# Second batch's token-plus-attention sum made once and centred by a product, with reordered waits, loads and filler products, in a one-core tower kernel

## The chip, the cores and the metric

One core of one Trainium2 chip runs the kernel. The time is the device time of a run in microseconds (us); the profile is one execution of the same program, with a time and a span of its own. PE is the matrix engine, with PEld for its weight loads, DVE the vector engine, ACT the scalar engine, POOL GpSimd, and SP the engine that here only issues transfers.

## The reference

Two images (batches), 1024 tokens of 64 features each. Three stages follow one another:

```python
h = tok(x)                      # patches of 16, DFT, one matrix: 2 x 1024 x 64
n = layernorm(h)
xi, res = split(n @ W_in)       # 128 + 128
u = silu(causal_conv4(xi) + conv_b)
dl, Bm, Cm = split(u @ W_x)     # 16, 64, 64
delta = softplus(dl @ W_dt + b_dt)
y = selective_scan(u, delta, -exp(A_log), Bm, Cm, D)
h = h + (y * silu(res)) @ W_out            # z in the kernel
n = layernorm(h)
f = relu(n @ Wi.T + bi)
for l in range(2):              # route: one of 16 experts per group of 32 tokens
    f = relu(f @ Ws[l] + bs[l] + f @ Wr[l, e].T + br[l, e] + f)
out = h + f @ Wo.T + bo
```

## The kernel before

It is one hand-ordered program: at the end of each engine's block stands a list of calls (`swish(1)`, `first_in(1)`, ...), and that list is the order of the engine's queue. Engines are joined by semaphores alone. Everything is computed feature-major, 128 partitions by 1024 tokens, in two halves `c` of 512; `b` is the batch. Each of the four PSUM pairs `ps[b][p]` holds two halves.

The first layernorm, the convolution and `u` come first; then the scan. It is exact with only the first of 64 states on nearly all tokens plus the last 8 tokens (`ends_*`), when a flag says so; the `general` loops are branched over. For each batch DVE runs `first_in`, `steps_sum`, `weighted`, `decayed`, `sums`, `first_out`, `first_state` and `gated`, fed by ACT (`softplus`, `decay`, `rdecay`) and PE. PE then makes z, tokens plus attention: `z_opened(b)` adds the tokens by an identity (`c_ii`), `z_closed(b)` adds the states by `wout`. z is wanted twice: centred for the second layernorm, and turned to token rows (`rows_of_z`) for the sum at the end (`residual`, where DVE adds `bo`). Batch 0 copies z on DVE (`z_copied(0)`) and centres the copy by the matrix `c_kc` (`centered2`). Batch 1 computes the centred z a second time from tokens and states, with centred matrices (`zc_opened`, `zc_closed` with `wout[:, 1]`), and copies z only for the rows. The layernorm goes on with `square2` (ACT), `variance2` (PE), `rstd2` (ACT), `norm2` (DVE).

The expert stage runs per batch and half: `ffn_in` (PE), `relu_in` (ACT), then twice `ffn_layer` (PE: 4 bias products from `bparts`, then 16 products of 32 tokens each with the weights `wsel` of their group), `relu` (ACT) and `ffn_turn` (PE transposes), a copy, and at the end `ffn_out` and `out_rows`. Batch 0's expert stage runs beside batch 1's scan.

`wsel` is filled by 64 transfers of 128 KB inside the chip, one for each group of 32 tokens; groups 0 to 31 belong to batch 0. SP issues the even groups and POOL the odd ones, in order, as soon as the last of the summed experts is copied. `keep_warm(n, bank)` issues n products of zeros whose result nobody reads.

Of the kernel before, what the change touches and what calls it, by code (L numbers as in the profile page):

```python
# [12 lines left out]
DM = 64  # L13
DI = 128
# [4 lines left out]
NG = 64  # L19
# [16 lines left out]
def tower(nc, x, tok_w, w_in, conv_k, conv_b, w_x, w_dt, b_dt, a_log, d_par, w_out,  # L36
# [5 lines left out]
    with ctx:  # L42
# [31 lines left out]
        wout = sb("wout", [DI, 2, DM])  # L74
        wmean = sb("wmean", [DI, 1])
# [147 lines left out]
        def _(sp):  # L223
# [28 lines left out]
            even = list(range(0, NG, 2))  # L252
            load_experts(0)
            sp.wait_ge(ld["s_rid"], 16)
            picked = routes(even[0:4])
            for k in range(1, 4):
                load_experts(k)
                if k < 3:
                    picked.update(routes(even[4 * k:4 * k + 4]))
# [3 lines left out]
            picked.update(routes(even[12:32]))  # L263
# [13 lines left out]
        def _(pool):  # L277
# [6 lines left out]
            odd = list(range(1, NG, 2))  # L284
            load("s_rid", rid[:, :], route.rearrange("(a n) -> a n", a=1))
            pool.wait_ge(ld["s_rid"], 16)
            picked = routes(odd[0:12])
# [9 lines left out]
            load("s_attv", wout[:, 0, :], w_out)  # L297
# [33 lines left out]
            picked.update(routes(odd[12:16]))  # L331
# [3 lines left out]
            picked.update(routes(odd[16:32]))  # L335
            pool.wait_ge(s_exv, 2)
            pool.wait_ge(s_exa, 6)
            for g in odd:
# [3 lines left out]
        def _(act):  # L342
# [137 lines left out]

            def relu_in(b, c):
# [47 lines left out]
            softplus(1, 0)  # L529
            decay(1, 1)  # L530
            square2(0)
            decay(1, 0)
            rdecay(1, 1)
            rstd2(0)
            end_decay(1)
            rdecay(1, 0)
            ends_copied(1)
            relu_in(0, 0)
            relu_in(0, 1)
            relu(0, 0, 0)  # L540
# [16 lines left out]
        def _(pe):  # L557
# [91 lines left out]
            def delta(b, c):  # L649

                pe.wait_ge(s_prep, 1)
                pe.wait_ge(s_u, 2 * b + 2)
# [47 lines left out]
            def with_states(b, to, w):  # L700

                for c in range(2):
                    pe.wait_ge(s_yg, at(b, c))
                    last = mm(to[64 * c:64 * c + 64, :], wout[:, w, :], half(slot(b, K1), c), start=False, stop=True,  # L704
# [42 lines left out]
            def ffn_in(b):  # L747
                pe.wait_ge(s_xn2, b + 1)
                if b == 0:
                    pe.wait_ge(s_rsc, 1)  # L750
                for c in range(2):
                    rows = slice(64 * c, 64 * c + 64)
                    mm(half(ps[b][1], c), wiT[rows, :], half(slot(b, K2), 0)[rows, :], start=True, stop=True).then_inc(s_wi, 1)

            def ffn_layer(b, c, l):


                if l == 0:
# [11 lines left out]
                if l == 0 and b == 1 and c == 1:  # L770
                    pe.wait_ge(s_zc, 2)
                for i in range(4):
                    mm(to[:, 128 * i:128 * i + 128], onehott[:, g0 + per * i:g0 + per * i + per, :], bparts[:, l, :],  # L773
                       start=i == 0, stop=False, skip_group_check=True)
# [99 lines left out]
            centered2()  # L874
            rows_of_z(0)
            first_out(1)
            variance2(0)
            ends_in_out(1)
            ffn_in(0)
            lanes = lanes_of(1)  # L880
            ffn_layer(0, 0, 0)
            ffn_layer(0, 1, 0)
            ffn_turn(0, 0, 0)
            ffn_turn(0, 1, 0)
            general(1, lanes)
            ffn_layer(0, 0, 1)
            ffn_layer(0, 1, 1)
            zc_opened()
            zc_closed()
            ffn_turn(0, 0, 1)  # L890
            z_closed(1)
            variance2(1)
            ffn_turn(0, 1, 1)
            ffn_out(0, 0)
            ffn_out(0, 1)
            ffn_in(1)
            rows_of_z(1)
# [12 lines left out]
        def _(dve):  # L910
# [229 lines left out]
            def z_copied(b):  # L1140
                dve.wait_ge(s_zr, b + 1)
                v.tensor_copy(half(cr[b], 0), z_of(b)).then_inc(s_zc, 1)
# [159 lines left out]
```

## Time and profile before

| | us |
|---|---|
| median of 3 runs (lowest, highest) | 106.6 (106.47, 107.25) |
| the profiled execution's own time | 105.91 |
| its span | 104.1 |
| busy in the span: PE, DVE, ACT | 88.3, 58.6, 53.3 |
| mean granted PE clock, share of full speed | 0.984 |

The 1.8 us between the profiled execution's time and its span lie ahead of the first and behind the last instruction. Busy shares are means over stages with different limits, so the stretches have to be read one by one; the rows are further down.

### The profile page before, as it was taken

To read this page: it belongs to the slowest core of one execution; us is meant where nothing else is said; L and a number is where in the kernel's file an instruction comes from. 1 tells how busy PE (TensorE), PEld (TensorE's weight loads), DVE (VectorE), ACT (ScalarE), POOL (GpSimd) and SP (SyncE) were. 2 spreads that over 40 slices of the span, in tenths; PEclk is the share of its full clock that TensorE was granted. 3 is DMA by queue.
4 is the path that set the end of the run, shared out by engine and by line. 5 is a ranking of instruction groups with operands and counts; after the bars stand their busy time and mean duration, and the time that the engine had idled before them with its cause. 6 is when DMAs were issued, how large, how long until landed. Compare 5 with 4: busy or idle time off the path is not lost.

```text
span 104.1 us, 1958 instructions
## 1 busy us (share of the span) xinstructions
PE 88.3 (85%) x608; PEld 46.6 (45%) x609; DVE 58.6 (56%) x120; ACT 53.3 (51%) x86; POOL 41.2 (40%) x65
## 2 busy tenths in 40 slices
PE   5989674957799999979998897984888999899990
PEld 2364322413353556453642432541666537477670
DVE  2007011062891599999668769999989008325160
ACT  0403011045709995794988997689226425332400
POOL 3000199782399997000039999985000000000000
PEclk9999999999999999999999999999669999999999
DMA  1999999999999990000009999999866450310004
GB/s 35 194 200 195 207 186 193 223 238 192 298 286 213 179 164 11 0 0 0 3 13 295 320 317 314 315 323 318 278 209 206 134 202 0 84 26 0 6 0 101
DMA packets 19977, 16.87 MB, mean 162 GB/s; under 512 B 5771, under 2 KB 18766, under 8 KB 19966
## 3 DMA queue, kind: packets, MB, share of 16 engines
q1 hardware_dynamic: 16198, 11.02, 46.8%
q0 software_dynamic: 2016, 4.88, 15.7%
q10 hardware_dynamic: 1752, 0.84, 4.8%
q8 instruction: 5, 0.08, 0.4%
q14 instruction: 6, 0.05, 0.2%
HBM read 7.82 MB, written 0.52 MB: 80 GB/s over the span
## 4 chain that ended last, share of the span: by engine, by line
PE 38%; DMA 18%; SPq 17%; DVE 9%; ACT 8%; issue 6%; ACTq 0%; DVEq 0%
SPq L267 15%; DMA xs<-in_x 13%; PE ps L778 7%; DMA wsel<-wexp 5%; PE ps L797 4%; PE ps L634 4%; PE ps L582 4%; PE ps L773 3%; PE ps L787 2%; DVE tok L977 2%; PE ps L622 2%; PE ps L616 2%; DVE xs L1008 2%; PE ps L653 2%; PE ps L704 2%
## 5 line engine op out<-in xcount | busy, mean ns | idle before, releaser
L339 POOL DMA_DIRECT2D wsel<-wexp x32 | 17.2, 539 | 13.4 <-ACT wexp L385 12.7
L582 PE MATMUL ps<-xs,weff 128*128 128x512 f32 x32 | 14.5, 597 | 3.0 <-DMA xs<-in_x 3.0
L316 POOL TENSOR_TENSOR wrn<-wrn,wsh 128x512 f32<-128x512 f32 x8 | 12.1, 1508 | 1.6 <-DMA wrn<-in_L_ffn_Wr 1.0
L582 PEld LDWEIGHTS ps<-xs,weff 128*128 128x128 f32 x32 | 5.8, 190 | 10.0 <-issue 10.0
L488 ACT ACTIVATE xs<-ps 128x512 f32<-128x512 f32 x8 | 4.8, 598 | 10.2 <-PE ps L778 10.2
L778 PE MATMUL ps<-wsel,xs 128*32 128x128 f32 x256 | 9.7, 298 | 0.0
L392 ACT ACTIVATE tok<-ps 64x512 f32<-64x512 f32 x4 | 4.1, 1018 | 10.7 <-PE ps L582 10.7
L827 PE MATMUL ps<-warm 128*128 128x512 bf16 x25 | 8.2, 479 | 1.4 <-DVE warm L921 1.2
L977 DVE COPY tok<-ps 64x512 f32<-64x512 f32 (+2 forms) x5 | 3.2, 688 | 9.7 <-PE ps L582 9.7
L634 PE MATMUL ps<-xn,w_conv 64*128 64x512 f32 x32 | 7.4, 600 | 0.5 <-DVE xn L988 0.5
L778 PEld LDWEIGHTS ps<-wsel,xs 128*32 128x32 f32 x256 | 7.3, 119 | 1.0 <-issue 0.2
L1147 DVE COPY xs<-ps 128x512 f32<-128x512 f32 x6 | 4.1, 690 | 5.6 <-PE ps L787 5.4
L787 PE MATMUL ps<-cst,xs 128*128 128x128 f32 x32 | 5.2, 285 | 0.4
L821 PEld LDWEIGHTS ps<-cst,wrn 128*128 128x128 f32 x32 | 3.8, 141 | 3.6 <-issue 3.4
L280 POOL DMA_DIRECT2D w_in<-in_L_attn_W_in x2 | 1.1, 539 | 10.8 <-issue 10.8
L827 PEld LDWEIGHTS ps<-warm 128*128 128x128 bf16 x26 | 2.8, 118 | 5.7 <-issue 3.3
L773 PE MATMUL ps<-bparts,onehott 96*128 96x128 bf16 x32 | 3.3, 230 | 2.2 <-ACT xs L484 1.1
L1045 DVE TENSOR_TENSOR_SCAN xs<-onecol,xs 128x512 f32<-128x512 f32 x4 | 5.0, 1238 | 0.0
L634 PEld LDWEIGHTS ps<-xn,w_conv 64*128 64x128 f32 x32 | 3.1, 185 | 3.8 <-issue 3.6
L787 PEld LDWEIGHTS ps<-cst,xs 128*128 128x128 f32 x32 | 3.4, 140 | 3.0 <-issue 1.9
L653 PE MATMUL ps<-u,wdelta 128*128 128x512 f32 x8 | 3.9, 611 | 0.9 <-ACT u L415 0.8
L933 DVE COPY weff<-ps 64x256 f32<-64x256 f32 x2 | 0.9, 428 | 6.7 <-PE ps L572 6.7
(150 smaller groups left out, 171.1 us busy)
## 6 DMA issues: line engine op xcount, KB each, us to landing
wsel<-wexp SPq DMA_DIRECT2D x32, 128.0 KB, 3.2
wsel<-wexp POOLq DMA_DIRECT2D x32, 128.0 KB, 3.9
xs<-in_x SPq DMA_DIRECT2D x7, 512.0 KB, 11.1
wrn<-in_L_ffn_Wr SPq DMA_DIRECT2D x4, 512.0 KB, 10.2
xs<-in_x ACTq DMA_DIRECT2D x1, 512.0 KB, 7.4
out_tokens<-xs SPq DMA_DIRECT2D x4, 128.0 KB, 2.0
taps<-in_L_attn_conv_k POOLq DMA_DIRECT2D x1, 256.0 KB, 9.0
cst<-shape_constants POOLq DMA_DIRECT2D x1, 160.0 KB, 8.9
```

Source lines behind the costliest of these rows:

```text
L267: sp.dma_start(wsel[:, g:g + 1, :, :], wexp[:, bass.ds(picked[g], 1), :, :]).then_inc(s_sel[g // 32][g // 16 % 2], 16)
L316: pool.tensor_tensor(wrn[:, l, e:e + 4, :], wrn[:, l, e:e + 4, :], bc(wsh[:, l:l + 1, :], [HID, 4, HID]), ALU.add).then_inc(s_pre, 1)
L339: pool.dma_start(wsel[:, g:g + 1, :, :], wexp[:, bass.ds(picked[g], 1), :, :]).then_inc(s_selp[g // 32][g // 16 % 2], 16)
L582: last = mm(half(ps[b][0], k), weff[:, q, :, :], xs[:, b, 8 * k:8 * k + 8, V * q:V * q + V], start=q == 0, stop=q == 3)
L634: last = mm(half(ps[b][1], c), w_conv[64 * c:64 * c + 64, k, :], xn[b][64 * c:64 * c + 64, k:k + HL], start=k == KC - 1, stop=k == 0)
L653: mm(half(ps[b][1], c), wdelta[:, :], half(u[b], c), start=True, stop=True).then_inc(s_dz, 1)
L773: mm(to[:, 128 * i:128 * i + 128], onehott[:, g0 + per * i:g0 + per * i + per, :], bparts[:, l, :], start=i == 0, stop=False, skip_group_c ...
L778: last = mm(to[GT * k:GT * k + GT, 128 * i:128 * i + 128], h[:, t:t + GT], wsel[:, g0 + per * i + k, l, :], start=False, stop=True, skip_g ...
L787: last = nc.tensor.transpose(ps[b][1][:, cols], slot(b, K1)[:, cols], ident)
L827: mm(bank, warm[:, 0:128], warm[:, :], start=True, stop=True)
L977: v.tensor_copy(to[:, first:first + src.shape[1], :], src).then_inc(s_tokB, 1)
L1045: v.tensor_tensor_scan(half(w, c), bc(onecol[:, 0:1], [128, HL]), half(w, c), 0.0 if c == 0 else w[:, HL - 1:HL], ALU.mult, ALU.add).then_ ...
```

## The change

Batch 1's z is copied and centred by `c_kc` like batch 0's, and `zc_opened`, `zc_closed`, the centred half of `wout` and DVE's `out_weights` go. Batch 0's copy of z moves from DVE to ACT (behind `softplus(1, 0)`); `rows_of_z` and `residual` of batch 0 move behind batch 0's `ffn_out`, and the two batches' rows get banks of their own. `variance2(0)` and `ends_in_out(1)` go ahead of `first_out(1)` on PE; on ACT `rstd2(0)` goes ahead of `rdecay(1, 1)`, and `relu_in(0, *)` ahead of `rdecay(1, 0)`. The bias products of an expert layer get a function of their own, `ffn_bias`, and are issued before what they used to wait for. `swish` makes the second half of u first, and each `delta` waits for its own half. `keep_warm` gets 6 products more ahead of `tokens(0, 0)` and 6 between it and `tokens(0, 1)`. Of batch 0's 32 groups SP now issues 10 and POOL 22; of batch 1's SP 22 and POOL 10.

```diff
-        wout = sb("wout", [DI, 2, DM])
-        wmean = sb("wmean", [DI, 1])
+        wout = sb("wout", [DI, DM])
...
+        sp_groups = [g for g in range(NG) if (g % 3 == 2) == (g < GB) or g == NG - 2]
+        pool_groups = [g for g in range(NG) if g not in sp_groups]
...
-            for g in even:
+            for g in sp_groups:
...
-            for g in odd:
+            for g in pool_groups:
...
             def swish(b):
-                for c in range(2):
+                for c in (1, 0):
                     act.wait_ge(s_xc, b + 1)
                     act.activation(half(u[b], c), half(ps[b][1], c), ACT.Silu, bias=cb[:, 0:1]).then_inc(s_u, 1)
...
+            def z_copied():
+                act.wait_ge(s_zr, 1)
+                act.activation(half(cr[0], 0), z_of(0), ACT.Copy).then_inc(s_zc, 1)
...
             def delta(b, c):
-                pe.wait_ge(s_u, 2 * b + 2)
+                pe.wait_ge(s_u, back(b, c))
...
             def z_closed(b):
-                with_states(b, z_of(b), 0).then_inc(s_zr, 1)
-
-            def centered2():
-                pe.wait_ge(s_zc, 1)
-                mm(zc_of(0), c_kc, half(cr[0], 0), start=True, stop=True).then_inc(s_z2, 1)
-
-            def zc_opened():
-                pe.wait_ge(s_yt, 2)
-                with_tokens(1, zc_of(1), c_cc)
-
-            def zc_closed():
-                with_states(1, zc_of(1), 1).then_inc(s_z2, 1)
+                with_states(b, z_of(b)).then_inc(s_zr, 1)
+
+            def centered2(b):
+                pe.wait_ge(s_zc, b + 1)
+                mm(zc_of(b), c_kc, half(cr[b], 0), start=True, stop=True).then_inc(s_z2, 1)
...
             def rows_of_z(b):
                 pe.wait_ge(s_zc, b + 1)
-                if b == 0:
-                    pe.wait_ge(s_yt, 1)
-                else:
-                    pe.wait_ge(s_t2c, 2)
-                to = half(ps[0][1], 1)
+                pe.wait_ge(s_t2c, 2)
+                to = half(ps[0][1], b)
...
+            def ffn_bias(b, c, l):
+                pe.wait_ge(s_bparts, 1)
+                pe.wait_ge(s_onehot, 1)
+                if l == 0 and b == 1 and c == 1:
+                    pe.wait_ge(s_zc, 2)
+                per, g0 = 128 // GT, (2 * b + c) * GB // 2
+                for i in range(4):
+                    mm(half(ps[b][0], c)[:, 128 * i:128 * i + 128], onehott[:, g0 + per * i:g0 + per * i + per, :], bparts[:, l, :],
+                       start=i == 0, stop=False, skip_group_check=True)
...
-            keep_warm(10, ps[1][0][:, 0:HL])
+            keep_warm(16, ps[1][0][:, 0:HL])
             tokens(0, 0, range(4))
+            keep_warm(6, ps[1][0][:, 0:HL])
             tokens(0, 1, range(4))
```

Where instructions move, the queues read as follows. First PE behind batch 1's `first_in`: L697 is `z_opened`, L704 `z_closed`, L721 `centered2`, L740 `rows_of_z`, L665 `first_out`, L745 `variance2`, L673 to L676 `ends_in_out`, L753 `ffn_in`, L773 the bias products and L778 the expert products. Before:

```order
L697 MATMUL ps<-tok,cst 64x512 x2
L721 MATMUL ps<-cr,cst 128x512
L740 MATMUL ps<-cst,cr 128x128 x4
L665 MATMUL ps<-u,wx 128x512 x2
L745 MATMUL ps<-xs,cst 128x512
L673 MATMUL ps<-onecol,safe 1x1 x2
L674 MATMUL ps<-u,wx 128x8
L675 MATMUL ps<-u,wx 128x8
L676 MATMUL ps<-wx,u 128x126
L753 MATMUL ps<-xs,wiT 128x512 x2
```

The same place of the changed kernel, whose lines stand some ten further down (L732 `centered2`, L745 `variance2`, L683 to L686 `ends_in_out`, L675 `first_out`, L751 `ffn_in`, L761 `ffn_bias`):

```order
L707 MATMUL ps<-tok,cst 64x512 x2
L732 MATMUL ps<-cr,cst 128x512
L745 MATMUL ps<-xs,cst 128x512
L683 MATMUL ps<-onecol,safe 1x1 x2
L684 MATMUL ps<-u,wx 128x8
L685 MATMUL ps<-u,wx 128x8
L686 MATMUL ps<-wx,u 128x126
L675 MATMUL ps<-u,wx 128x512 x2
L751 MATMUL ps<-xs,wiT 128x512 x2
L761 MATMUL ps<-bparts,onehott 128x128 x8
```

The rows of z have left the place, the variance and the ends stand ahead of the state's output product, and both halves' bias products follow `ffn_in` directly.

Second ACT, from the end of batch 1's softplus to batch 0's `relu_in`: L432 `decay`, L472 `square2`, L437 and L439 `rdecay`, L477 and L479 `rstd2`, L445 to L448 `end_decay`, L398 `ends_copied`, L484 `relu_in`. Before:

```order
L432 ACTIVATE xs<-xs,A 128x512
L472 ACTIVATE xs<-ps 128x512
L432 ACTIVATE xs<-xs,A 128x512
L437 ACTIVATE wrn<-xs,ceps 128x512
L439 ACTIVATE wrn<-wrn 128x512
L477 ACTIVATE xs<-ps,ceps 128x512
L479 ACTIVATE xs<-xs 128x512
L445 ACTIVATE ends<-xs,A 128x8
L447 ACTIVATE ends<-ends,ceps 128x8
L448 ACTIVATE ends<-ends 128x8
L437 ACTIVATE wrn<-xs,ceps 128x512
L439 ACTIVATE wrn<-wrn 128x512
```

The changed kernel there (L488 `z_copied`, L481 and L483 `rstd2`, L441 and L443 `rdecay`, L493 `relu_in`):

```order
L488 ACTIVATE cr<-ps 128x512
L436 ACTIVATE xs<-xs,A 128x512
L476 ACTIVATE xs<-ps 128x512
L436 ACTIVATE xs<-xs,A 128x512
L481 ACTIVATE xs<-ps,ceps 128x512
L483 ACTIVATE xs<-xs 128x512
L441 ACTIVATE wrn<-xs,ceps 128x512
L443 ACTIVATE wrn<-wrn 128x512
L449 ACTIVATE ends<-xs,A 128x8
L451 ACTIVATE ends<-ends,ceps 128x8
L452 ACTIVATE ends<-ends 128x8
L402 ACTIVATE ends<-ps 128x142
```

A copy has come in at the head, and batch 0's `rstd2` has moved ahead of batch 1's first `rdecay`; `relu_in` and the second `rdecay` follow in that order.

Third DVE behind batch 1's `gated` (its last product is L1138): L1142 copies z, L1147 is `ffn_copy`, L1152 `norm2`, L1165 `out_rows`, L1158 `residual`. Before:

```order
L1138 TENSOR_TENSOR xs<-xs,early 128x512 x2
L1142 COPY cr<-ps 128x512
L1147 COPY xs<-ps 128x512 x2
L1152 TENSOR_TENSOR xs<-ps,xs 128x512
L1165 TENSOR_TENSOR xs<-ps,resid 128x256 x2
L1158 TENSOR_TENSOR resid<-ps,bob 128x512
```

Now (L1142 `gated`, L1147 the copy of z, L1152 `ffn_copy`, L1163 `residual`, L1170 `out_rows`, L1157 `norm2`):

```order
L1142 TENSOR_TENSOR xs<-xs,early 128x512 x2
L1147 COPY cr<-ps 128x512
L1152 COPY xs<-ps 128x512 x2
L1163 TENSOR_TENSOR resid<-ps,bob 128x512
L1170 TENSOR_TENSOR xs<-ps,resid 128x256
L1157 TENSOR_TENSOR xs<-ps,xs 128x512
L1163 TENSOR_TENSOR resid<-ps,bob 128x512
L1170 TENSOR_TENSOR xs<-ps,resid 128x256
```

Batch 0's `residual` and first `out_rows` now stand ahead of batch 1's `norm2`.

## Rows read from the trace of the kernel before

**Rows 1.** Timeline of DVE (start, length, line and operation, idle time before it)

```profile
64.02 0.66 DVE L1142 COPY cr<-ps 128x512 f32<-128x512 f32 x1
...
70.30 0.69 DVE L1152 TENSOR_TENSOR xs<-ps,xs 128x512 f32<-128x512 f32 x1 [0.16 <-ACT xs L479]
...
74.11 0.69 DVE L1061 TENSOR_TENSOR cr<-ps,wrn 128x512 f32<-128x512 f32 x1
...
79.21 1.28 DVE L1138 TENSOR_TENSOR xs<-xs,early 128x512 f32<-128x512 f32 x2
```

**Rows 2.** Timeline of ACT, same columns

```profile
56.37 1.27 ACT L415 ACTIVATE u<-ps,cb 128x512 f32<-128x512 f32 x2
...
63.20 0.63 ACT L427 ACTIVATE xs<-xs 128x512 f32<-128x512 f32 x1
...
65.90 0.60 ACT L472 ACTIVATE xs<-ps 128x512 f32<-128x512 f32 x1 [1.04 <-PE ps L721]
...
68.92 0.69 ACT L477 ACTIVATE xs<-ps,ceps 128x512 f32<-128x512 f32 x1 [0.22 <-PE ps L745]
...
90.14 1.27 ACT L484 ACTIVATE xs<-ps,bib 128x512 f32<-128x512 f32 x2 [2.10 <-PE ps L753]
```

**Rows 3.** Timeline of PE around batch 1's scan, same columns

```profile
57.78 1.95 PE L653 MATMUL ps<-u,wdelta 128*128 128x512 f32 x4 [0.82 <-ACT u L415]
...
64.74 1.12 PE L721 MATMUL ps<-cr,cst 128*128 128x512 f32 x2 [0.57 <-DVE cr L1142]
...
66.14 1.88 PE L665 MATMUL ps<-u,wx 128*128 128x512 f32 x4
67.86 1.02 PE L745 MATMUL ps<-xs,cst 128*128 128x512 f32 x2
...
69.45 0.47 PE L676 MATMUL ps<-wx,u 128*128 128x126 f32 x2
71.04 1.13 PE L753 MATMUL ps<-xs,wiT 64*128 64x512 f32 x4 [1.13 <-DVE xs L1152]
...
73.58 1.86 PE L778 MATMUL ps<-wsel,xs 128*32 128x128 f32 x32
```

**Rows 4.** PE, two stretches: its time, busy time and count, then other engines; clock ninth

```profile
70.00:73.30 3.30, 1.16 (x5) 0.37 (x6) 2.92 (x7) 3.20 (x9) 1.72 (x4) 1.00 1.00 317
73.70:77.00 3.30, 2.78 (x48) 2.12 (x49) 3.15 (x11) 0.60 (x1) 0.00 (x0) 0.50 0.72 246
```

**Rows 5.** Timeline of PE in the tail

```profile
84.52 1.08 PE L704 MATMUL ps<-xs,wout 128*64 128x512 f32 x4
...
88.92 1.13 PE L753 MATMUL ps<-xs,wiT 64*128 64x512 f32 x4
...
91.04 0.38 PE L773 MATMUL ps<-bparts,onehott 96*128 96x128 bf16 x4 [0.40 <-issue]
91.35 1.08 PE L778 MATMUL ps<-wsel,xs 128*32 128x128 f32 x32
...
97.82 1.44 PE L787 MATMUL ps<-cst,xs 128*128 128x128 f32 x8
99.26 2.00 PE L797 MATMUL ps<-woT,xs 128*128 128x64 f32 x16
```

**Rows 6.** Chain that ended last: SP's sixteenth transfer of weights, from issue to landing

```profile
70.15 5.57 DMA wsel<-wexp
```

**Rows 7.** POOL's transfers of weights: timeline, and issue to landing

```profile
53.85 13.75 POOL L339 DMA_DIRECT2D wsel<-wexp  x25 [12.70 <-ACT wexp L385]
...
DMA to landing us min/median/max: 2.2/3.9/5.5
```

**Rows 8.** Timeline of PE at the start

```profile
8.02 2.32 PE L827 MATMUL ps<-warm 128*128 128x512 bf16 x10
11.39 3.67 PE L582 MATMUL ps<-xs,weff 128*128 128x512 f32 x8 [1.04 <-DMA xs<-in_x]
17.05 3.67 PE L582 MATMUL ps<-xs,weff 128*128 128x512 f32 x8 [1.99 <-DMA xs<-in_x]
```

More of the change, by code:

```diff
@@ L251, in _ @@
             early_groups, late_groups = list(range(0, GB, 2)), list(range(GB + GB // 2, 2 * GB))
-            even = list(range(0, NG, 2))
             load_experts(0)
             sp.wait_ge(ld["s_rid"], 16)
-            picked = routes(even[0:4])
+            picked = routes(sp_groups[0:4])
             for k in range(1, 4):
@@ L282, in routes @@
                 return {g: pool.value_load(rid[0:1, g:g + 1], min_val=0, max_val=NE - 1) for g in groups}
[L284 removed]
             load("s_rid", rid[:, :], route.rearrange("(a n) -> a n", a=1))
             pool.wait_ge(ld["s_rid"], 16)
[L287 removed]
+            picked = routes(pool_groups[0:12])
             pool.wait_ge(ld["s_x00"], 32)
@@ L532, in _ @@
             decay(1, 0)
+            rstd2(0)
             rdecay(1, 1)
-            rstd2(0)
             end_decay(1)
-            rdecay(1, 0)
             ends_copied(1)
@@ L539, in _ @@
             relu_in(0, 1)
+            rdecay(1, 0)
             relu(0, 0, 0)
@@ L698, in with_tokens, with with_states @@
                        start=True, stop=False, skip_group_check=True)
-            def with_states(b, to, w):
+            def with_states(b, to):
+                pe.wait_ge(ld["s_attv"], 48)
                 for c in range(2):
                     pe.wait_ge(s_yg, at(b, c))
-                    last = mm(to[64 * c:64 * c + 64, :], wout[:, w, :], half(slot(b, K1), c), start=False, stop=True,
+                    last = mm(to[64 * c:64 * c + 64, :], wout[:, :], half(slot(b, K1), c), start=False, stop=True,
                               skip_group_check=True)
@@ L769, in ffn_layer @@
                 to = half(ps[b][0], c)
[L770 to L774, printed above, removed]
                 for i in range(4):
@@ L873, in _ @@
             z_opened(1)
-            centered2()
-            rows_of_z(0)
-            first_out(1)
+            centered2(0)
             variance2(0)
             ends_in_out(1)
+            first_out(1)
             ffn_in(0)
+            ffn_bias(0, 0, 0)
+            ffn_bias(0, 1, 0)
             lanes = lanes_of(1)
@@ L887, in _ @@
             ffn_layer(0, 1, 1)
-            zc_opened()
-            zc_closed()
+            z_closed(1)
             ffn_turn(0, 0, 1)
-            z_closed(1)
+            ffn_turn(0, 1, 1)
+            centered2(1)
+            ffn_out(0, 0)
             variance2(1)
-            ffn_turn(0, 1, 1)
-            ffn_out(0, 0)
             ffn_out(0, 1)
+            rows_of_z(0)
+            rows_of_z(1)
             ffn_in(1)
-            rows_of_z(1)
+            ffn_bias(1, 0, 0)
+            ffn_bias(1, 1, 0)
             ffn_layer(1, 0, 0)
@@ L1138, in gated, with z_copied @@
                     v.tensor_tensor(half(slot(b, K1), c), half(y, c), half(gate[b], c), ALU.mult).then_inc(s_yg, 1)
-            def z_copied(b):
-                dve.wait_ge(s_zr, b + 1)
-                v.tensor_copy(half(cr[b], 0), z_of(b)).then_inc(s_zc, 1)
+            def z_copied():
+                dve.wait_ge(s_zr, 2)
+                v.tensor_copy(half(cr[1], 0), z_of(1)).then_inc(s_zc, 1)
             def ffn_copy(b, c, l):
@@ L1177, in _ @@
             delta_weights()
-            out_weights()
             routes()
@@ L1220, in _ @@
             weighted(1, 0)
-            residual(0)
             decayed(1, 0)
@@ L1240, in _ @@
             gated(1)
-            z_copied(1)
+            z_copied()
             ffn_copy(0, 0, 1)
             ffn_copy(0, 1, 1)
+            residual(0)
+            out_rows(0, 0)
             norm2(1)
-            out_rows(0, 0)
+            residual(1)
             out_rows(0, 1)
-            residual(1)
             ffn_copy(1, 0, 0)
```

33 lines of the change are left out of this document (15 added, 18 removed).

## The prediction

> **What bounds the kernel now.** I read the chain that ended last first. It says that SP's transfers of expert weights and then the expert stage of batch 0 set the middle of the kernel: SP's sixteenth transfer, the last of batch 0's, is issued at 70.15 and lands 5.57 us later [rows 6], at 75.7, and the second half of batch 0's first expert layer waits for it. But that chain names only what came last, so I then read the timelines of DVE, ACT and PE side by side from 56 us on. There a second chain runs level with the first: batch 1's scan. DVE has hardly a pause until the end of `gated` at 79.21 + 1.28 = 80.49 [rows 1], and everything that batch 1 still needs (z, its layernorm, its expert stage) comes behind that. The tail from `ffn_in(1)` at 88.92 on [rows 5] is a chain of small steps across PE, ACT and DVE with nothing beside it. So a gain has to come out of three places: DVE's work ahead of 80.5, the steps from 80.5 to 88.9, and the steps after that. The clock matters in one stretch: PE had 1.16 us of work in the 3.3 us up to 73.3, and in the 3.3 us from 73.7 the granted clock was 0.50, the lower of its two levels [rows 4]; there the 16 expert products took 1.86 us [rows 3] against 1.08 at the full level [rows 5].
>
> **Start.** Ten filler products take 2.32 us, 0.23 each [rows 8]. Six more ahead of `tokens(0, 0)` add 1.4 us to a pause of 1.04 us, at most 0.4 us late; six more behind it go into the pause of 1.99 us before `tokens(0, 1)`, which hangs on a transfer that lands just before 17.05 [rows 8]. What is late ahead of that transfer is lost in it (0.4 + 1.4 is less than 1.99). Both token products ran 3.67 us, so no slow clock is there to be cured. Cost 0, gain 0. `out_weights` on DVE and the order of SP's and POOL's register loads lie in pauses too: 0.
>
> **u's second half first.** The two halves of u end at 56.37 + 1.27 = 57.64, the first of them at 57.00 [rows 2]; `delta` starts at 57.78, 0.14 after both [rows 3]. Waiting for one half it starts at 57.14, so PE is 0.64 us earlier with `first_in` and with batch 0's z. The softplus that DVE's second scan needs is not: ACT works from u to 63.20 + 0.63 = 63.83 [rows 2] in one piece, in the old order. Of the 0.64 only 0.1 to 0.2 reaches DVE. For batch 0 the same swap gives about 0.1, as PE is busy with other products then; I count nothing for it.
>
> **Batch 0's z and layernorm.** z was there at 64.02 at the latest, when DVE began to copy it [rows 1], so with 0.64 gained by 63.4. The copy on ACT starts behind the softplus at 63.85. A copy of this shape from PSUM on ACT is as long as the square, 0.60 [rows 2]: done 64.45, against 64.68 now. `centered2` starts 64.5; from its start to the square was 65.90 - 64.74 = 1.16 [rows 2, 3], so the square runs 65.66 to 66.26. `variance2` now follows at once, at 66.3 and not at 67.86 [rows 3]. From its start to `rstd2` is 68.92 - 67.86 = 1.06, and from there to `norm2` 70.30 - 68.92 = 1.38 [rows 1 to 3]: `norm2` could start at 68.8, 1.5 us earlier. PE then still has the ends (68.88 to 69.92, 1.05) and `first_out` (66.14 to 67.86, 1.72) ahead of `ffn_in` [rows 3]: 66.3 + 0.95 + 1.05 + 1.72 = 70.0, against 71.04. That is 1.0 earlier, and `first_out` is what is late next.
>
> **DVE's chain of batch 1.** Two operations leave it: the copy, 0.66, and batch 0's `residual`, of the same shape as `norm2`, 0.69 [rows 1]. Operations overlap their neighbour's end, so I count 0.6 for each. With the 0.16 that `norm2` waited [rows 1] and the 0.1 of u that makes 1.4 us: `first_out(1, 1)` at 72.7 instead of 74.11, `gated` done at 79.1 instead of 80.49. Cover for it: ACT must deliver `rdecay(1, 0)` in time, which now stands behind `relu_in(0, *)`. `relu_in` starts 90.14 - 88.92 = 1.22 after `ffn_in` [rows 2, 5], at 71.2, and takes 1.27, the two steps of `rdecay` about 0.69 and 0.63, as `rstd2` and the softplus steps of that shape [rows 2], so it is done at 73.8. DVE wants it behind `first_out(1, 1)`, a product of the same 0.69 and three short ones, an estimate of 1.5 us: at 74.2. That leaves 0.4 us: whatever makes `ffn_in(0)` more than 0.4 us later than 70.0 now delays batch 1's scan, which it did not do before.
>
> **Batch 0's expert stage.** Without the bias products in the way the first expert product starts 0.25 behind the first half's `relu_in` (91.35 less 0.31 of bias, against 90.14 + 0.63), at 72.1. The weights: POOL issues one in 13.75 / 25 = 0.55 us, so its 22nd at 53.85 + 21 x 0.55 = 65.4, landed 3.9 (median) to 5.5 us later [rows 7], at 69.3 to 70.9. SP's ten are issued well before its sixteenth. So nothing waits for weights. Batch 1 took 97.82 - 91.35 = 6.5 us from its first expert product to the last turn's start [rows 5]; less three biases, plus about 0.7 for `rdecay` ahead of the `relu`, batch 0 ends its second layer near 78.4, ahead of `gated`. So batch 0's stage gains more than 3 us, all of it cover.
>
> **From `gated` to `ffn_in(1)`.** `z_closed(1)` takes about 1.1 [rows 5] behind 79.1: 80.2. Copy 0.66: 80.9. PE makes two turns meanwhile and takes `centered2` at 81.25; square 82.4 to 83.0; `ffn_out(0, 0)`, half of 2.00 [rows 5], keeps `variance2` until 83.2; `rstd2` 84.25 to 85.6. `norm2` does not start there. In DVE's queue it now stands behind `residual(0)`, which waits for `rows_of_z(0)`, which on PE stands behind `variance2` and `ffn_out(0, 1)`: 83.2 + 0.95 + 1.0 + 0.6 = 85.7. Then `residual` 0.62, `out_rows` half a row's work, about 0.35, and `norm2` 0.69: 87.4. `ffn_in(1)` at 87.4 against 88.92: 1.5 us earlier, 1.4 of it from the scan. So making z once is worth almost nothing by itself: what the two products with centred matrices cost before comes back as copy, product and queue.
>
> **Tail.** Four bias blocks of 0.31 to 0.38 [rows 5] leave the way between `ffn_in(1)` and the last turn. The first two go whole (0.65); the others move into pauses for `relu` and give perhaps 0.2. Bounds 0.35 (the first alone) and 1.4 (all four); I take 0.85, since PE's own work sets the pace for most of it.
>
> **Sum.** 1.5 + 0.85 = 2.35 us off the profiled execution: 105.91 becomes 103.55. The median stands 0.69 above that execution, so 106.6 becomes 104.25. With the bounds of the tail and 0.4 us either way on the waits between engines, this case gives 103.4 to 105.1.
>
> **Rivals.** First: **the clock falls in a new hole.** PE has little to do from 63.3 to 66.3: `centered2` alone. The stretch after which the clock fell to 0.50 for 3.3 us looked much the same, one small step and two pauses [rows 4]. Against it: the pauses of 1.04 and 1.99 at the start, between dense products, were followed by products at full speed [rows 8]. If it falls near 66.3 for 3.3 us, PE loses 1.65 us, `ffn_in(0)` comes at 71.65, `rdecay(1, 0)` passes its 0.4 of slack, and the scan loses 1.25: 105.5.
>
> Second, the slower end: **the same fall, lasting until `ffn_in(0)` is done.** Then `variance2`, the ends, `first_out` and `ffn_in` lose 0.95 + 0.4 + 1.72 + 0.9 = 4.0 us; less 0.4 of slack the scan is 3.6 later than forecast: 107.85. It turns slower than before as soon as `ffn_in(0)`'s result loses 2.75 us, and needs a clock that stays low longer than the one fall the trace shows.
>
> Third: **the weights come late through POOL.** If POOL's 22 transfers land only at about 76, as SP's sixteenth does now, batch 0's second half starts 2.9 late, its second layer ends near 81.3, `z_closed(1)` stands behind it on PE and is 2.1 later: 106.35, the change undone. The rows speak against it: POOL's landing took at most 5.5 us [rows 7], and it would have to take over 7.7. The Trainium skill (DMA: Bandwidth & Descriptors, section SWDGE vs HWDGE vs iDMA) points the other way: plain transfers belong on SP or ACT, whose descriptors hardware makes, and GpSimd is for irregular ones. By that rule moving six of batch 0's loads from SP to POOL is this rival; the trace has POOL's transfers landing in 3.9 us and SP's sixteenth in 5.57, so here it does not bear the rule out.
>
> **How the numbers follow.** Forecast 0.66; clock falls once 0.17; stays low 0.05; weights late 0.06; better than forecast 0.06, at about 103.2 (if `norm2(1)` finds DVE free, it gains up to 1.1 of what `residual` costs). A change of this kernel under 1% (1.07 us) can hardly be told from none, so faster means below 105.5: the forecast, the better case and nearly half of the single fall, 0.79; same 0.14; slower 0.07. The range leaves out the late weights, the lasting fall and the end of the better case: 103.1 to 105.9.
>
> **What would show it.** `delta` of batch 1 0.6 us after `residual`'s product or less; `gated` done near 79.1; `ffn_in(0)` near 70.0, with a clock of 1.00 from 66 to 78; no wait for weights on PE; `norm2(1)` released by DVE's own queue or PE's rows of z and not by ACT; expert products without bias between them. I am wrong if `gated` is not about 1.4 us earlier, if a low clock shows anywhere between 63 and 75, or if the distance from `ffn_in(1)` to the last turn has not shrunk from 8.9 us to about 8.05.

## The result and the profile after

| | before | changed |
|---|---|---|
| median us, ten executions each | 107.48 (106.47 to 109.47) | 103.07 (101.67 to 104.45) |
| ratio, 95% interval | | 0.955 (0.949 to 0.961) |
| profiled execution, its span | 105.91, 104.1 | 101.71, 99.8 |
| granted PE clock, mean | 0.984 | 0.996 |

The change takes 4.2 us off the profiled execution where 2.35 was forecast; the median lies a little under the forecast's range. Executions of one kernel differ, mostly with the clock that they were granted, and every ratio here and below compares only those within 1.5% of their kernel's fastest. At a mean clock of 0.99 or more the kernel before took 105.06 to 105.75 us in all comparisons (median 105.38) and the changed kernel 101.67 to 102.8 (median 102.0), 3.4 us less.

Four stretches between marks that both profiles show, and their forecasts, divide the 4.3 us of span:

| stretch | before | after | difference | forecast |
|---|---|---|---|---|
| start to `centered(1)`, first layernorm of batch 1 | 46.54 | 45.72 | -0.82 | 0 |
| `centered(1)` to end of `gated` | 33.95 | 32.37 | -1.58 | -1.4 |
| end of `gated` to `ffn_in(1)` | 8.43 | 8.12 | -0.31 | -0.1 |
| `ffn_in(1)` to last `ffn_out` | 10.34 | 8.77 | -1.57 | -0.85 |

The chain that ended last, by line, for the changed kernel:

```profile
DMA xs<-in_x 13%; PE ps L780 4%; PE ps L644 4%; PE ps L592 4%; PE ps L799 4%; PE ps L789 3%; PE ps L632 2%; DVE tok L981 2%; PE ps L626 2%; PE ps L745 2%; PE ps L732 2%; PE ps L663 2%; PE ps L669 2%; DVE xs L1012 2%; PE ps L715 2%
```

The transfers of expert weights [rows 6] are gone from it. The start on PE (start, length, line, operation, count, idle time before), to be read against [rows 8]:

```profile
8.09 3.62 PE L829 MATMUL ps<-warm 128*128 128x512 bf16 x16
11.55 3.60 PE L592 MATMUL ps<-xs,weff 128*128 128x512 f32 x8
15.20 1.24 PE L829 MATMUL ps<-warm 128*128 128x512 bf16 x5
16.89 3.67 PE L592 MATMUL ps<-xs,weff 128*128 128x512 f32 x8 [0.45 <-DMA xs<-in_x]
```

The pauses are filled, and the second token product still waits for its transfer. PE in the middle, against [rows 3]:

```profile
56.37 1.95 PE L663 MATMUL ps<-u,wdelta 128*128 128x512 f32 x4 [0.24 <-ACT u L419]
...
65.35 1.12 PE L745 MATMUL ps<-xs,cst 128*128 128x512 f32 x2 [0.69 <-ACT xs L476]
...
67.34 1.88 PE L675 MATMUL ps<-u,wx 128*128 128x512 f32 x4
69.16 1.13 PE L751 MATMUL ps<-xs,wiT 64*128 64x512 f32 x4
70.22 0.62 PE L761 MATMUL ps<-bparts,onehott 96*128 96x128 bf16 x8
71.12 1.95 PE L780 MATMUL ps<-wsel,xs 128*32 128x128 f32 x64 [0.28 <-ACT xs L493]
```

`variance2` (L745) stands ahead of `first_out` (L675), `ffn_in(0)` (L751) follows with no idle time, and the 64 records of a first expert layer (L780) run in one piece: no wait for weights. The same two stretches as in [rows 4]:

```profile
70.00:73.30 3.30, 2.79 (x74) 2.13 (x72) 3.07 (x10) 2.97 (x6) 0.92 (x2) 1.00 0.99 316
73.70:77.00 3.30, 3.21 (x80) 2.79 (x78) 2.85 (x9) 1.87 (x4) 0.00 (x0) 1.00 0.66 221
```

PE has 2.79 us of work in the first instead of 1.16, and the clock in the second is 1.00 instead of 0.50. ACT, against [rows 2]: the copy of z (L488) behind the softplus, and `relu_in(0)` (L493).

```profile
62.91 0.58 ACT L488 ACTIVATE cr<-ps 128x512 f32<-128x512 f32 x1
...
70.38 1.27 ACT L493 ACTIVATE xs<-ps,bib 128x512 f32<-128x512 f32 x2 [0.30 <-PE ps L751]
```

DVE, against [rows 1]: `gated` (L1142), the copy of batch 1's z (L1147), `residual(0)` (L1163), `out_rows` (L1170), `norm2(1)` (L1157).

```profile
76.81 1.28 DVE L1142 TENSOR_TENSOR xs<-xs,early 128x512 f32<-128x512 f32 x2
79.26 0.69 DVE L1147 COPY cr<-ps 128x512 f32<-128x512 f32 x1 [1.17 <-PE ps L715]
...
84.34 0.69 DVE L1163 TENSOR_TENSOR resid<-ps,bob 128x512 f32<-128x512 f32 x1 [3.19 <-PE ps L740]
85.13 0.42 DVE L1170 TENSOR_TENSOR xs<-ps,resid 128x256 f32<-128x256 f32 x1
85.47 0.68 DVE L1157 TENSOR_TENSOR xs<-ps,xs 128x512 f32<-128x512 f32 x1
```

`gated` ends at 78.09. `norm2(1)` has its input when ACT's `rstd2` ends, which is 83.70 + 0.63 = 84.33 by the row below. Why it starts only at 85.47 is in the rows above: `residual(0)` stands ahead of it in the queue and waits 3.19 us for PE's rows of z.

```profile
83.70 0.63 ACT L483 ACTIVATE xs<-xs 128x512 f32<-128x512 f32 x1
```

So 85.47 - 84.33 = 1.14 us go to the order of a queue. The tail on PE, against [rows 5], with two rows ahead of it, eight turns that wait for nothing and the product behind them:

```profile
79.16 1.09 PE L789 MATMUL ps<-cst,xs 128*128 128x128 f32 x8
80.08 1.05 PE L732 MATMUL ps<-cr,cst 128*128 128x512 f32 x2
...
86.21 1.13 PE L751 MATMUL ps<-xs,wiT 64*128 64x512 f32 x4 [1.55 <-DVE xs L1157]
87.27 0.62 PE L761 MATMUL ps<-bparts,onehott 96*128 96x128 bf16 x8
88.17 1.95 PE L780 MATMUL ps<-wsel,xs 128*32 128x128 f32 x64 [0.28 <-ACT xs L493]
90.06 0.65 PE L789 MATMUL ps<-cst,xs 128*128 128x128 f32 x4
90.55 0.39 PE L761 MATMUL ps<-bparts,onehott 96*128 96x128 bf16 x4
90.84 0.66 PE L789 MATMUL ps<-cst,xs 128*128 128x128 f32 x4
91.33 0.39 PE L761 MATMUL ps<-bparts,onehott 96*128 96x128 bf16 x4
91.65 1.96 PE L780 MATMUL ps<-wsel,xs 128*32 128x128 f32 x64
93.54 1.44 PE L789 MATMUL ps<-cst,xs 128*128 128x128 f32 x8
94.98 2.00 PE L799 MATMUL ps<-woT,xs 128*128 128x64 f32 x16
```

From `ffn_in` to the first expert product it is 1.96 instead of 2.43, and from there to the last turn (93.54) 5.37 instead of 6.47.

### The profile page after: what moved, and what is told of

It reads as the page before. It is cut to its first block, busy times and chain, and to the rows that moved or that the text cites. A ratio compares the mean times of both kernels' runs of the same rounds, so it can differ in the third digit from the quotient of the medians.

```text
span 99.8 us, 1971 instructions
## 1 busy us (share of the span) xinstructions
PE 87.8 (88%) x614; PEld 47.9 (48%) x615; DVE 57.9 (58%) x116; ACT 53.5 (54%) x87; POOL 40.8 (41%) x65
## 4 chain that ended last, share of the span: by engine, by line
PE 36%; ACT 22%; DVE 16%; DMA 13%; issue 6%; SPq 3%; DVEq 0%; ACTq 0%
DMA xs<-in_x 13%; PE ps L780 4%; PE ps L644 4%; PE ps L592 4%; PE ps L799 4%; PE ps L789 3%; PE ps L632 2%; DVE tok L981 2%; PE ps L626 2%; PE ps L745 2%; PE ps L732 2%; PE ps L663 2%; PE ps L669 2%; DVE xs L1012 2%; PE ps L715 2%
## 5 line engine op out<-in xcount | busy, mean ns | idle before, releaser
L320 POOL TENSOR_TENSOR wrn<-wrn,wsh 128x512 f32<-128x512 f32 x8 | 11.8, 1478 | 1.1 <-DMA wrn<-in_L_ffn_Wr 0.5
L829 PE MATMUL ps<-warm 128*128 128x512 bf16 x37 | 11.2, 455 | 1.2 <-DVE warm L931 1.2
L780 PE MATMUL ps<-wsel,xs 128*32 128x128 f32 x256 | 7.8, 274 | 0.6 <-ACT xs L493 0.6
L829 PEld LDWEIGHTS ps<-warm 128*128 128x128 bf16 x38 | 4.0, 112 | 7.4 <-issue 3.9
L1152 DVE COPY xs<-ps 128x512 f32<-128x512 f32 x6 | 4.0, 688 | 5.9 <-PE ps L789 5.7
L780 PEld LDWEIGHTS ps<-wsel,xs 128*32 128x32 f32 x256 | 6.7, 110 | 1.3 <-ACT xs L493 0.9
L823 PE MATMUL ps<-cst,wrn 128*128 128x128 f32 x32 | 4.5, 273 | 0.1
L799 PEld LDWEIGHTS ps<-woT,xs 128*128 128x128 f32 x32 | 4.0, 191 | 1.2 <-issue 0.7
```

The costliest lines, as they stand in the source:

```text
L320: pool.tensor_tensor(wrn[:, l, e:e + 4, :], wrn[:, l, e:e + 4, :], bc(wsh[:, l:l + 1, :], [HID, 4, HID]), ALU.add).then_inc(s_pre, 1)
L780: last = mm(to[GT * k:GT * k + GT, 128 * i:128 * i + 128], h[:, t:t + GT], wsel[:, g0 + per * i + k, l, :], start=False, stop=True, skip_g ...
L799: last = mm(to[:, DM * i:DM * i + DM], hv[:, i, :], woT[:, :], start=i == 0, stop=True, skip_group_check=True)
L823: last = nc.tensor.transpose(experts_to(k)[:, 128 * i:128 * i + 128], wrn[:, l, e + i, :], ident)
L829: mm(bank, warm[:, 0:128], warm[:, :], start=True, stop=True)
```

## The experiments

The theory after the result, ahead of these runs: the early bias products are worth the whole 1.57 us of the tail, `norm2(1)`'s place costs 1.1, and the fillers, the division of the weights and batch 0's order are cover that must only not be late. Each rival stands in its expectation. Times below without a ratio are from the profiles, between the marks of the table above.

**1. Bias products back inside the layers** (everything else as changed).

```diff
                 to = half(ps[b][0], c)
+                ffn_bias(b, c, l)
...
-            ffn_bias(0, 0, 0)
-            ffn_bias(0, 1, 0)
```

(and the other six calls likewise)

> The changed kernel with the bias products back inside each expert layer, behind its waits. If the four bias blocks of batch 1 leave the tail whole (8.77 us from ffn_in(1) to ffn_out in the changed kernel, 10.34 before), the tail goes back to 10.3 and batch 0's layers end about 1.6 later, which passes their 1.05 us of slack ahead of z_closed(1) and costs up to 0.5 more: 1.6 to 2.1 us slower than the changed kernel. If the forecast's size was right (only the first two blocks whole), 0.85 us.

Median 104.23, ratio to before 0.978 (0.972 to 0.985). `ffn_in(1)` to last `ffn_out` 10.20 against 8.77, and `gated` to `ffn_in(1)` 8.35 against 8.12: 1.66 in all, as the first rival said. In the tail it is 1.43 of the 1.57. The other 0.14 (10.34 before, 10.20 here) is the place of `rows_of_z(1)`: it stood between `ffn_in(1)` and the bias products, and the change has it ahead of `ffn_in(1)`, a move that the description of the change leaves out. Runs 2, 11 and 12, with the early biases and `rows_of_z(1)` behind `ffn_in(1)`, have tails of 8.90 to 8.91; the changed kernel and its other variants with early biases have 8.76 or 8.77, but for run 7, whose clock fell there.

**2. The same edit alone, on the kernel before**: `ffn_bias` as in the change, its eight calls at the same places of the old list.

```diff
+            def ffn_bias(b, c, l):
...
             ffn_in(0)
+            ffn_bias(0, 0, 0)
+            ffn_bias(0, 1, 0)
```

> The kernel before with the bias products alone moved ahead of what they waited for, as in the changed kernel. If they lay whole on the tail, it shortens from 10.34 to about 8.8 us and the kernel is 1.5 us faster than before; batch 0's second half still waits for its weights, so its blocks give at most 0.4 more. By the forecast's term 0.85 us.

Median 104.41, ratio 0.975 (0.963 to 0.986). The tail is 8.90 (-1.44), and `gated` to `ffn_in(1)` 6.68 instead of 8.43. Its PE:

```profile
73.25 1.08 PE L782 MATMUL ps<-wsel,xs 128*32 128x128 f32 x32 [0.39 <-ACT xs L484]
76.02 1.08 PE L782 MATMUL ps<-wsel,xs 128*32 128x128 f32 x32 [1.69 <-issue]
...
78.62 1.96 PE L782 MATMUL ps<-wsel,xs 128*32 128x128 f32 x64
80.50 1.08 PE L697 MATMUL ps<-tok,cst 128*64 128x512 f32 x4
...
87.35 1.13 PE L753 MATMUL ps<-xs,wiT 64*128 64x512 f32 x4
```

The second half still waits 1.69 us for its weights. But batch 0's layers end at 80.50, level with `gated` (80.67); in the kernel before they ended at 82.07, 1.58 after `gated`, when the products of batch 1's centred z (L697) could start:

```profile
81.06 1.08 PE L778 MATMUL ps<-wsel,xs 128*32 128x128 f32 x32
82.07 1.08 PE L697 MATMUL ps<-tok,cst 128*64 128x512 f32 x4
```

So in the kernel before batch 0's stage held batch 1's z: from the end of these layers to `ffn_in(1)` it is 6.85 us in both, and the 1.57 by which they end earlier arrive whole. Not all of that is the edit's. In the kernel before the second half's first layer ran partly at the low clock, and by its rows (75.96 to 76.47 for a bias block that takes 0.33 at 92.36, 76.47 to 77.78 for products that take 1.01) some 0.5 us is the clock's, an estimate; the clock is 1.00 throughout here. One edit alone takes 3.0 us off the span, 1.9 between the medians.

**3. The old division of the weights** in the changed kernel.

```diff
-        sp_groups = [g for g in range(NG) if (g % 3 == 2) == (g < GB) or g == NG - 2]
+        sp_groups = list(range(0, NG, 2))
```

> The changed kernel with SP loading the even groups and POOL the odd ones again. If batch 0's stage is cover with 1.05 us of slack, SP's sixteenth transfer lands near 75 while the second half's layer wants its weights at 72.1: 2.8 us later there, 1.7 us in the end. If the batch 0 stage had more slack than that, or the weights land earlier because their issue starts earlier, 0.

Median 105.77, ratio 0.991 (0.980 to 1.001): most of the gain is gone. PE at batch 0's first expert layer:

```profile
71.93 1.08 PE L780 MATMUL ps<-wsel,xs 128*32 128x128 f32 x32 [0.28 <-ACT xs L493]
75.64 1.08 PE L780 MATMUL ps<-wsel,xs 128*32 128x128 f32 x32 [2.63 <-issue]
```

The second half waits 2.63 us, the granted clock then reads 0.79 (75 to 78 us) and 0.64 (78 to 81), and `gated` to `ffn_in(1)` grows from 8.12 to 10.76: 2.64 where 1.7 was expected.

**4. The new division alone, on the kernel before** (the counts of the waits follow).

```diff
-            even = list(range(0, NG, 2))
+            even = sp_groups
...
-            odd = list(range(1, NG, 2))
+            odd = pool_groups
```

> The kernel before with the new division of the weights' loads alone. In the kernel before the second half's first layer was ready 0.52 us ahead of its weights, so the wait goes and F, the start of ffn_in(1), comes up to 0.5 us earlier; the low clock and the bias products stay: 0.3 to 0.6 us faster than before. If the weights were what held the middle of the kernel, as its chain says, 2 us or more.

Median 107.02, with no usable ratio: the profiled execution had a low clock in the second token product (5.37 us for 3.67) and from 73 to 80 us. PE did not wait for weights in it. Its one execution at a mean clock of 0.995 took 103.78, some 1.3 less than before's at such a clock. Inconclusive in the median.

**5. u and `delta` in the old order.**

```diff
-                for c in (1, 0):
+                for c in range(2):
...
-                pe.wait_ge(s_u, back(b, c))
+                pe.wait_ge(s_u, 2 * b + 2)
```

> The changed kernel with u's first half first again and both deltas waiting for both halves. If the 0.83 us gained ahead of batch 1's u is mostly a scan of batch 0 that happened to run 1.64 us and not 2.14, this costs about 0.15 in batch 0 and 0.3 in batch 1: 0.4 us. If the swap made the early gain, 0.8 to 1.1 us, with u of batch 1 starting near 56.3 again.

Median 102.61, ratio 0.962 (0.954 to 0.970). `delta(1)` starts 11.22 after `centered(1)` instead of 10.65, so the swap does move it by 0.57; `gated` ends 32.38 after it against 32.37. Nothing arrives. In batch 0 it is worth 0.18 (`delta(0)` starts 10.36 after `centered(0)`, as in the kernel before, and not 10.18).

**6. Batch 0's z copied on DVE again**, and not on ACT.

```diff
             steps_sum(1, 1)
+            z_copied(0)
             steps_sum(1, 0)
```

> The changed kernel with batch 0's copy of z back on DVE between the two halves of steps_sum. If DVE's queue sets batch 1's scan, the copy's 0.6 us shows whole in the distance from centered(1) to the end of gated (32.37 us in the changed kernel, 33.95 before) and in the end: 0.6 us slower. If the chain over ACT (copy, square, rstd2, rdecay) sets it, DVE's copy ends 0.2 us later than ACT's and the cost is 0.2 us or less.

Median 102.77, ratio 0.959 (0.950 to 0.967). `centered(1)` to `gated` 32.82 against 32.37: 0.45 of the 1.58, between the two rivals. The times do not show it: two executions at a clock of 0.994 took 101.83 and 101.96.

**7. Batch 1's z and its centred form made apart again** (`out_weights` and the second half of `wout` back too; all else as changed).

```diff
+            zc_opened()
+            zc_closed()
             z_closed(1)
...
-            centered2(1)
```

> The changed kernel with batch 1's centred z computed a second time from tokens and states, as before, instead of copied and centred by a product. If PE's queue sets the steps from gated to ffn_in(1) (it has work without a pause from 77.6 to 84.7), the square comes earlier but variance2 stands behind products that wait for the later copies: 0.3 to 0.7 us slower. If making z once is what gained there, 1.5 us or more slower; if the copy and the product are the longer way, faster.

Median 103.71, ratio 0.974 (0.966 to 0.982). `gated` to `ffn_in(1)` 8.64 against 8.12. Later, at 88.6, the clock fell in this profile (64 expert records took 3.61 us), so the span is not compared.

**8. `norm2(1)` ahead of batch 0's residual.**

```diff
+            norm2(1)
             residual(0)
             out_rows(0, 0)
-            norm2(1)
             residual(1)
```

> The changed kernel with batch 1's norm2 ahead of batch 0's residual and first out_rows on DVE. If norm2 waits in the changed kernel only for its place in the queue (rstd2 ends 84.33, norm2 starts 85.47), ffn_in(1) comes 1.1 us earlier and so does the end: a ratio to the changed kernel near 0.989. If PE's rows of z or the outputs set that place, less than 0.3 us.

Median 102.76, ratio 0.954 (0.945 to 0.962). Its DVE:

```profile
80.31 1.28 DVE L1142 TENSOR_TENSOR xs<-xs,early 128x512 f32<-128x512 f32 x2
...
87.86 0.69 DVE L1157 TENSOR_TENSOR xs<-ps,xs 128x512 f32<-128x512 f32 x1 [3.22 <-ACT xs L483]
```

`norm2` now follows ACT's `rstd2`; `gated` to `ffn_in(1)` is 7.02, 1.10 less. The span of this execution does not show it, since its start was late (two others, at 0.998 and 1.0, took 101.25 and 101.5):

```profile
6.96 3.17 PE L582 MATMUL ps<-cst,early 72*128 72x64 f32 x16 [1.79 <-DMA early<-in_L_tok_W]
9.93 5.81 PE L829 MATMUL ps<-warm 128*128 128x512 bf16 x16
15.58 3.60 PE L592 MATMUL ps<-xs,weff 128*128 128x512 f32 x8
```

The sixteen fillers take 5.81 us instead of 3.62, and the first token product starts 4.0 us later than in the changed kernel's profile.

**9. Ten fillers ahead and none between**, as before the change.

```diff
-            keep_warm(16, ps[1][0][:, 0:HL])
+            keep_warm(10, ps[1][0][:, 0:HL])
...
-            keep_warm(6, ps[1][0][:, 0:HL])
```

> The changed kernel with 10 filler products ahead of the first token product and none between the two. If the fillers lie in waits for transfers and no clock depends on them, 0 (within 0.3 us). If they keep the clock from falling in the wait of 2 us for the second part of x, some executions show a lower mean clock and the median is 0.5 to 1.5 us slower.

Median 103.06, ratio 0.961 (0.950 to 0.971): the changed kernel's time. Even at a low clock (0.61 and 0.53 from 8 to 12 us) its ten fillers took 4.01 us, and the second token product still waited 1.20 for its transfer.

**10. No fillers at these two places.**

```diff
-            keep_warm(16, ps[1][0][:, 0:HL])
...
-            keep_warm(6, ps[1][0][:, 0:HL])
```

> The changed kernel with no filler product ahead of the first token product or between the two (the 11 at the very start stay). If fillers keep the clock up for the token products, these run at the low clock in some or all executions, 7 us instead of 3.6 each, and the end comes 2 to 5 us later. If fillers only delay them when the clock is low anyway (16 of them took 5.2 to 5.8 us in three profiles and not 3.6), no execution is slower than the changed kernel's and the slowest ones improve: median 0.5 to 1 us faster.

Median 102.22 (102.11 to 102.65), ratio 0.968 (0.956 to 0.980). PE at the start:

```profile
11.92 9.71 PE L592 MATMUL ps<-xs,weff 128*128 128x512 f32 x16 [3.70 <-DMA xs<-in_x]
```

After 3.70 us of idle time the clock is 0.50 and both token products together take 9.71; they end at 21.6 against 20.6. By these two profiles fillers are worth about 1 us where the clock holds; by the times this is not shown, since all four executions (102.11 to 102.65) lie within those of the changed kernel at 0.99 or more, and the slowest is far under its 104.45. Where the clock falls anyway, 22 fillers stand in the way: run 8's second token product starts at 20.31 and ends at 23.9, while run 12, with ten and a clock as low from 8 to 14 us, ends it at 20.9. Neither theory had both halves.

**11. What the others point to, together**: the edits of runs 7, 8 and 9, and on PE, where moved calls leave their old places,

```diff
+            zc_opened()
+            zc_closed()
             ffn_turn(0, 0, 1)
+            z_closed(1)
+            variance2(1)
             ffn_turn(0, 1, 1)
...
             ffn_in(1)
+            rows_of_z(1)
```

> A version from the experiments: the changed kernel with the centred z of batch 1 made a second time, norm2(1) ahead of batch 0's rows on DVE, variance2(1) ahead of both ffn_out on PE, the second rows of z behind ffn_in(1), and 10 fillers ahead of the first token product as before. From the end of gated to ffn_in(1) 8.12 us in the changed kernel, 7.01 with norm2 first, 6.68 in the kernel before with early biases; by the lengths of the products on PE 6.0 to 6.5 here: 1.6 to 2.1 us faster than the changed kernel, span near 98. If the copies on DVE or a clock fall hold it, 1.1 or less, as with norm2 first alone.

Median 100.85 (100.72 to 101.73) against 106.46 of before in the same comparison, ratio 0.958 (0.944 to 0.972). Its profile's span is 98.9, `gated` to `ffn_in(1)` 6.49. Of the 1.63 us gained there 0.9 is left in the span: the start is 0.59 longer, with batch 0's first scan at 2.20 instead of 1.64, and the tail 0.14. Its own executions are the fastest here, against 101.67 and more for the changed kernel. The ratio does not show it, since the executions of before that it divides by took 105.07 to 106.46 here and 106.47 to 107.7 in the first comparison.

**12. The same with z made once** (`z_closed(1)` stands ahead of both turns and `variance2` behind `ffn_out(0, 0)`, as in the change; the centred half of `wout` and `out_weights` go again).

```diff
-            zc_opened()
-            zc_closed()
...
+            centered2(1)
             ffn_out(0, 0)
+            variance2(1)
```

> The kernel of the run with everything together, but with z of batch 1 made once, as in the changed kernel: norm2 of batch 1 ahead of residual of batch 0, the second rows of z behind ffn_in(1), ten fillers ahead and none between. If making z once is worth 0.5 us by itself wherever it stands (so much the changed kernel gained against the one that makes it twice), gated to ffn_in(1) falls below 6.48 us, to about 6.0, and the kernel is half a microsecond faster than the one with everything together. If instead the gain came only because the second product and its copy stood in one queue with residual, the longer chain (copy, product by the centring matrix, square) sets norm2 now: gated to ffn_in(1) 7.0 as with norm2 first, 0.5 slower than everything together, median about 101.4.

Median 102.13 (101.29 to 103.33), ratio 0.960 (0.950 to 0.970); `gated` to `ffn_in(1)` 7.02. Its PE, from `z_closed` (L715) over `variance2` (L745) to `ffn_in(1)` (L751):

```profile
78.48 1.58 PE L715 MATMUL ps<-xs,wout 128*64 128x512 f32 x4 [0.69 <-DVE xs L1141]
...
82.66 1.12 PE L745 MATMUL ps<-xs,cst 128*128 128x512 f32 x2
...
85.95 1.13 PE L751 MATMUL ps<-xs,wiT 64*128 64x512 f32 x4 [0.89 <-DVE xs L1156]
```

The same three in run 11 (L716, L754, L760):

```profile
78.41 1.40 PE L716 MATMUL ps<-xs,wout 128*64 128x512 f32 x4
...
81.34 1.13 PE L754 MATMUL ps<-xs,cst 128*128 128x512 f32 x2
...
85.17 1.13 PE L760 MATMUL ps<-xs,wiT 64*128 64x512 f32 x4
```

From the end of `gated` (78.93 and 78.68) `variance2` starts 3.73 later with z once and 2.66 with z twice. Made once, z must be copied before it can be centred. That chain, and not `ffn_out(0, 0)` ahead of it in the queue, sets `variance2` in run 12: the square ends at 82.61, 0.05 ahead of it, the same distance as in batch 0 of the changed kernel, where nothing stands between (65.30 and 65.35).

```profile
82.01 0.60 ACT L476 ACTIVATE xs<-ps 128x512 f32<-128x512 f32 x1 [3.55 <-PE ps L732]
```

With run 7, where `variance2` stood 4.31 behind `gated`, this gives the sign: z once gains 0.5 while the second product stands ahead of `variance2` in a long queue, and loses 0.5 where `variance2` can follow at once. (Of the 1.07 between runs 11 and 12 at `variance2` only 0.53 reaches `ffn_in(1)`, which in run 11 follows PE's own products without a pause.)

## Why the prediction was right or wrong, point by point

The mechanisms named were mostly at work, but the sum failed at the tail: all four bias blocks left it, 1.43 us, where 0.85 was taken, and a move counted as nothing gave 0.14 more. Two more steps failed: the start was put at 0, and batch 0's stage was called cover. The median lies by the prediction's better case (103.2), but not for its reason, that `norm2(1)` finds DVE free: it waited 1.14 us.

- **Start: counted as 0, measured -0.82.** 0.16 is the landing of the transfer; 0.18 lies from there to batch 0's `delta`, all of it the u swap (run 5), which I put at about 0.1 and did not count. 0.48 comes between batch 0's `delta` and `centered(1)`, where one scan on DVE (L1012, L1008 before) took 2.14 before and 1.64 after. The change does not touch it, and in the runs it took from 1.22 to 2.20, so this part is no gain of the change. "What is late ahead of that transfer is lost in it" holds at the full clock alone (runs 6 and 8).
- **u's second half first: right on PE,** 0.57 for 0.64. At `gated` nothing of it arrives (run 5), where the sum had 0.1.
- **Batch 0's z and layernorm: right.** `ffn_in(0)` at 69.16, 0.84 ahead of the forecast 70.0, as much as the whole kernel was ahead; `first_out` does bind it.
- **DVE's chain: right in size,** -1.58 for -1.4, of which the copy is 0.45 (run 6) where I took 0.6. The other 1.13, batch 0's `residual` among it, was not tried alone.
- **"All of it cover" failed for the kernel before.** There batch 0's layers ended 1.58 after `gated`, on PE's queue ahead of the products of batch 1's centred z (rows in run 2), so the chain that the prediction set aside did hold them. Run 2 shows that freeing them is worth 1.75, its clock's part included. The forecast of this stretch came out near all the same (-0.31 for -0.1), which is luck: the change spends what it frees. 1.10 us goes to `norm2`'s place behind `residual(0)` (run 8), which the prediction named; the other 0.34 lies between run 8 and run 2, which makes z twice.
- **"Making z once is worth almost nothing":** +0.5 as the change stands (run 7), -0.5 in a better order (run 12).
- **Tail: the term that was mis-sized,** -1.57 for -0.85; from `ffn_in(1)` to the last turn it is 7.33 and not about 8.05. The biases are 1.43 of it (run 1; 1.44 in run 2), the prediction's upper bound, and `rows_of_z(1)` the other 0.14. It fails at "the others move into pauses for `relu` and give perhaps 0.2". They do move into pauses, and for that reason are nearly free. The pause was inside a row: from the start of eight turns to the next product it is 1.44 where they wait for `relu` (97.82 to 99.26 in [rows 5]) and 0.92 where they do not (79.16 to 80.08 in the changed kernel). Two bias blocks put between them, 0.61 us, lengthen that stretch by 0.15 (90.06 to 91.65 is 1.59). The second layer gains 0.64, the first 0.46 (its second bias block, and two groups of 32 products that run as one of 64), the way to it 0.47, the 0.14 included. (By its own bounds the lower end of this case was 103.3, not 103.4.)
- **Weights through POOL: right that they come in time.** The Trainium skill (DMA: Bandwidth & Descriptors, section SWDGE vs HWDGE vs iDMA) gives plain transfers to SP or ACT. In this case giving POOL more of them did better: with SP at 16 of batch 0's groups PE waits 2.63 us, with SP at 10 and POOL at 22 not at all.
- **The clock in the new hole** did not fall in this profile. It fell elsewhere: at the start (runs 4, 5, 8, 9, 10 and 12), after a wait for weights (run 3), in batch 0's first expert layer (run 4), in the tail (run 7). The prediction had taken the start for safe because the pauses of one profile were followed by full speed.

Of the 4.4 us by medians 3.4 remain at a clock of 0.99 or more. The rest goes with how often each kernel's clock falls; why it falls less often in the changed one is left open.

## What to carry to other kernels

Work that waits for nothing (a bias product, which only opens a sum) belongs in the pauses of the queue that is the bound, and such pauses hide inside grouped rows: compare a group's time with the same instructions where they run without a wait. Before a stage is called cover, look at what its engine does when the critical input is there. And a shared intermediate is only cheaper where its extra copy is off the way: the queue's order, more than the number of products, set the price of z here.

## What the hardware showed that was not expected

The same scan of 128 x 511 elements took 1.22 to 2.20 us in profiles of kernels that treat it alike (2.14 before, 1.64 after), while the one behind it took 1.48 in both. All fourteen profiles together point at POOL, which sums experts (L316, L320 after) until about then. In the three where these sums had ended when batch 0's second scan began (39.64, 41.86 and 40.19 us in runs 5, 8 and 4) it took 1.28, in the eleven others 1.47 or 1.48; batch 1's two scans, with POOL only issuing transfers, took 1.22 and 1.28 in every one. In runs 2 and 7 the first scan took 1.22, and the first operation of `weighted` behind the second scan 1.47 instead of 0.74. That POOL is the cause was not tried by a run without its sums.

PE can be busy without a gap and stay at the low clock. Run 8's start, by stretches: length, busy time and count of PE, PEld, DVE, ACT and POOL, granted clock, DMA share, GB/s.

```profile
4.00:8.00 4.00, 2.21 (x12) 1.33 (x11) 0.00 (x0) 1.04 (x1) 0.00 (x0) 0.94 1.14 209
8.00:10.00 2.00, 2.00 (x12) 2.00 (x12) 0.00 (x0) 0.00 (x0) 0.00 (x0) 0.50 1.17 193
10.00:12.00 2.00, 2.00 (x6) 0.69 (x5) 1.76 (x3) 0.79 (x2) 0.00 (x0) 0.50 1.15 209
12.00:14.00 2.00, 2.00 (x6) 0.76 (x5) 0.12 (x1) 0.00 (x0) 1.40 (x3) 0.50 1.15 200
```

PE had a pause of 1.79 us, and then from 8 to 14 us it worked without one at 0.50. And in run 6 the clock's rows read 1.00 while sixteen fillers took 5.44 us, 0.34 each for the 0.23 of [rows 8]: there the two records disagree.
